# Reordering the first and last steps of a gated-delta decoder layer, with four transfers moved from SyncE's queue to ScalarE's

### What is the reference?

```python
mixed = silu(causal_conv4(W_qkv @ layernorm(x)))        # q, k, v
q, k = l2norm(q), l2norm(k)
for t in tokens:                                        # per head
    state = state * exp(g_t)
    state = state + k_t (beta_t * (v_t - k_t state))^T
    core_t = q_t state
core = rmsnorm(core) * (1 + norm_w) * silu(z)
x = x + core @ W_out.T
x = x + (softmax(ln(x)^T ctx / 16, over the rows) applied to ctx)
x = x + ffn(ln(x), ternary(w1), ternary(w2))            # gelu between
```

### What was edited?

- Step 0: ScalarE makes the first four of the second half's decays after the taps of units 6 and 7 and after the high part of the next step's weights, no longer before them.
- Step 1: VectorE's `finish_decays(1)` stands after `convolve(1, 2)`, no longer ahead of `convolve(1, 1)`. The other steps keep it where it was.
- Step 15: SyncE issues four of the eight transfers of `xinv`; ScalarE issues the other four, between the second and the third silu of z.
- Tail: TensorE computes output units 0 and 1 ahead of the row-norm sums, and 2 and 3 behind them; VectorE adds unit 1 just ahead of tile 2.

```diff
@@ SyncE, step(n)
-                for b in range(QB):
+                for b in range(QB if last else QB // 2):
@@ ScalarE, period
                 inverse_norms(n)
-                if not n.at_least(1):
-                    decays(1, range(EARLY))
                 for u in (6, 7):
                     tap3(n, u)
                 if not n.last():
                     split(n.next())
+                if not n.at_least(1):
+                    decays(1, range(EARLY))
@@ ScalarE, after the last period
-            for u in range(4):
-                silu_z(Step(NK - 1), u)
+            silu_z(Step(NK - 1), 0)
+            silu_z(Step(NK - 1), 1)
+            act.wait_ge(s_xout, 16 * NK)
+            act.wait_ge(s_xfree, 16 * NK)
+            for b in range(QB // 2, QB):
+                for par in range(2):
+                    nc.scalar.dma_start(xinv[b * HALF + par:(b + 1) * HALF:2, :, b * HALF:(b + 1) * HALF],
+                                        scr_x[(NK - 1) % 2, b, par].rearrange("g c t -> c g t")).then_inc(s_xin, 16)
+            silu_z(Step(NK - 1), 2)
+            silu_z(Step(NK - 1), 3)
@@ VectorE, period
                 convolve(n, 2)
                 if two is not None:
                     add_out(two, (0, 1))
+                if n.at_least(1) and not n.at_least(2):
+                    finish_decays(n)
                 inverse_rows(n)
...
-                if not n.last():
-                    finish_decays(n.next())
+                    if not n.last():
+                        finish_decays(n.next())
@@ VectorE, tail
-            add_out(Step(NK - 1), (0, 1), last_bank)
+            add_out(Step(NK - 1), (0,), last_bank)
...
-                if t in (4, 6):
+                if t in (2, 4, 6):
                     add_out(Step(NK - 1), (t // 2,), last_bank)
@@ TensorE, tail
-            project_out(Step(NK - 1), (0,), final=True)
+            project_out(Step(NK - 1), (0, 1), final=True)
...
-            project_out(Step(NK - 1), (1, 2, 3), final=True)
+            project_out(Step(NK - 1), (2, 3), final=True)
```

### What did one profiled run look like?

The page is one execution under the profiler, slowest core; times in us unless marked ns, Lnnn a source line. Parts: engine busy times, 40 slices in busy tenths (PEclk is TensorE's granted clock), DMA queues, the critical chain, the costliest instruction groups (busy, mean ns, idle before and its releaser), DMA issues. The chain is left out here.

```text
span 789.4 us, 16979 instructions
## 1 busy us (share of the span) xinstructions
PE 719.7 (91%) x5330; PEld 584.0 (74%) x5330; DVE 644.6 (82%) x1240; ACT 506.3 (64%) x907; POOL 502.5 (64%) x1024
## 2 busy tenths in 40 slices
PE   5977689999999999999999999999999998785788
PEld 4645368877787878787878787878787877673478
DVE  4858849988898989898989898989898988648783
ACT  3666867676768585858585849495858676123671
POOL 3504878487878787878787878787878773220100
PEclk9989899999999999999999999999999999976979
DMA  3200030203030303020202020212121118100001
GB/s 99 68 0 28 1 93 29 68 1 96 1 93 0 93 7 86 13 80 13 80 16 77 27 67 29 64 33 60 35 59 38 32 39 296 33 1 1 2 0 54
DMA packets 54258, 37.80 MB, mean 48 GB/s; under 512 B 39120, under 2 KB 43472, under 8 KB 53840
## 3 DMA queue, kind: packets, MB, share of 16 engines
q1 hardware_dynamic: 54224, 37.38, 16.3%
HBM read 32.12 MB, written 5.24 MB: 47 GB/s over the span
## 5 line engine op out<-in xcount | busy, mean ns | idle before, releaser
L781 DVE SCALAR_TENSOR_TENSOR arena<-bank,w_tap,arena 128x504 f32<-128x504 f32 (+2 forms) x384 | 254.1, 724 | 30.1 <-ACT arena L485 27.5
L378 POOL TENSOR_TENSOR sub_t<-sub_a,sub_x 128x126 f32<-128x126 f32 (+22 forms) x476 | 181.0, 380 | 85.3 <-DVE sub_a L817 46.8
L380 POOL TENSOR_TENSOR sub_x<-sub_x,sub_t 128x126 f32<-128x126 f32 (+22 forms) x476 | 186.5, 392 | 37.3
L1033 PE MATMUL bank<-x_hi,w_split 128*128 128x512 f32 x512 | 191.7, 423 | 10.2 <-DVE core L866 5.6
L1033 PEld LDWEIGHTS bank<-x_hi,w_split 128*128 128x128 f32 x512 | 98.9, 193 | 47.4 <-DVE arena L781 15.1
L1182 PE MATMUL bank<-w_out,core 128*128 128x256 f32 x512 | 123.5, 391 | 4.4 <-DVE core L866 2.2
L485 ACT ACTIVATE arena<-bank,w_tap 128x512 f32<-128x512 f32 x128 | 85.9, 686 | 43.9 <-PE bank L1033 43.9
L1182 PEld LDWEIGHTS bank<-w_out,core 128*128 128x128 f32 x512 | 97.8, 194 | 20.8 <-DVE attn L875 2.8
L1033 PE MATMUL bank<-x_lo,w_split 128*128 128x512 f32 x256 | 102.0, 399 | 0.0
L1033 PE MATMUL bank<-x_hi,wz_split 128*128 128x512 f32 x256 | 93.6, 418 | 7.5 <-DVE arena L781 6.9
L396 POOL TENSOR_TENSOR sqsum<-sqsum,osq 128x1024 f32<-128x1024 f32 x32 | 76.6, 2393 | 32.8 <-DVE sub_x L744 15.3
(11 more groups left out here) (152 smaller groups left out, 1361.2 us busy)
## 6 DMA issues: line engine op xcount, KB each, us to landing
w_raw<-in_w_qkv SPq DMA_DIRECT2D x16, 512.0 KB, 3.6
w_out<-in_w_out SPq DMA_DIRECT2D x16, 257.0 KB, 3.2
wz_raw<-in_w_z SPq DMA_DIRECT2D x16, 256.0 KB, 2.8
sub_x<-in_eye SPq DMA_DIRECT2D x16, 256.0 KB, 2.7
scr_x<-sub_x SPq DMA_DIRECT2D x16, 256.0 KB, 2.0
xinv<-scr_x SPq DMA_DIRECT2D x128, 32.0 KB, 2.2
arena<-in_w SPq DMA_DIRECT2D x2, 1024.0 KB, 5.5
attn<-in_x SPq DMA_DIRECT2D x2, 512.0 KB, 4.0
```

What stands on the lines that cost most here:

```text
L378: nc.gpsimd.tensor_tensor(sub_t[:, 0:c, 0:r], a_col, x_row, ALU.mult).then_inc(s_sub, 1)
L380: nc.gpsimd.tensor_tensor(sub_x[:, 0:c, s + 1:], sub_x[:, 0:c, s + 1:], sub_t[:, 0:c, 0:r], ALU.subtract).then_inc(s_sub, 1)
L781: ins = nc.vector.scalar_tensor_tensor(out, pre, w_tap[n.slot][:, blk * TAPS + tap:blk * TAPS + tap + 1], out, ALU.mult, ALU.add)
L1033: ins = mm(out, split[:, a, col(kc)], x[:, kc, x_cols], start=(k == 0), stop=(k == len(terms) - 1))
```

### How long did it take before?

| | |
|---|---|
| profiled execution, its own time | 791.2 us |
| its span | 789.4 us |
| mean granted TensorE clock | 0.965 of full speed |
| TensorE matmul busy | 719.7 us, 91% |
| VectorE, ScalarE, GpSimd busy | 82%, 64%, 64% |
| the 16 products of the first solve stage (L1124), step 14, from 613.25 us | 2.05 us |
| the same 16 products, step 15, from 686.16 us | 3.17 us |
| tail: first output unit on TensorE, from 699.51 us (8 products) | 2.83 us |
| tail: row-norm sums on TensorE (L1241), from 702.14 us | 3.41 us |
| tail: second output unit added by VectorE (L875) | 709.21 to 709.90 us |
| tail: first tile scaled (L934) | 710.10 us |

### What was predicted before the run?

The prediction took TensorE to bound the middle. Gains of 3.5, 2.0, 2.0, 1.1 and 0.3 us sum to 8.9 us, less about 0.6 for losses, giving 780.0 us, range 776.0 to 785.5.

### What happened to the run time?

New time over old: 0.9896, so faster.

The changed kernel took 779.47 us (median of 4 runs, 777.80 to 780.54) against 788.48 us for the kernel before (785.94 to 788.88). The ratio is 0.9896, with a 95% interval from 0.9878 to 0.9915: 8.2 us less, and between 6.7 and 9.6. The plain medians differ by 9.0.

The account below looks back on a forecast made before the run.

Parts of the forecast that it names:

- Step 0: taps and split weights ahead of the decays: End of step 0: with taps and split first, both are ready before 62.2, winning 3.5 us of TensorE's 3.76 us wait.
- Step 1: `finish_decays` moved into a wait of VectorE: Step 1: behind convolution 2, finish_decays should fall into VectorE's own wait for the inverse norms, winning 2.0 us.
- The full middle carries the early gain to the end: Middle, bound by TensorE: time won before it should carry through to the end; no separate size given.
- Step 15: four transfers on each of two queues: Step 15, before the solve: four issues per queue need some 2.6 us, not 5.13; the last lands 2.0 us earlier.
- the solve's first 16 products may keep the clock they had in step 14: Step 15's solve: with half the idle time before it, these products take 2.05 us, not 3.17, winning another 1.1 us.
- Tail: output units 0 and 1 ahead of the norm sums: Tail: scaling tile 0 starts about 1.0 us earlier, the later add costs 0.7 us, so 0.3 us is won.
- About 0.6 us taken off for losses: Whole kernel: about 0.6 us subtracted from the summed gain of 8.9 us for what may be lost on the way.

### Why was the prediction right, and where two of its terms were not?

The forecast was 780.0 us, 8.3 less than before: five terms with a sum of 8.9, and 0.6 taken off. Measured were 779.47 us, 9.0 less by the medians and 8.2 by the ratio (0.9896, 0.9878 to 0.9915). The main cause of the outcome is the beginning: with its two edits alone the kernel fell by 6.6 us (ratio 0.9916, 0.9884 to 0.9949), because ScalarE and VectorE no longer held up TensorE with work that could wait. The transfers shared between two queues alone gave 3.6 us (0.9931 to 0.9978), and the tail order alone 1.7 us (0.9965 to 0.9994). By the ratios the parts add up to 11.9 us, more than the 8.2 of the whole, with intervals of 1.2 to 2.6 us to either side on each part. By the medians they are 5.1, 3.8 and 0.7, in sum 9.6 against 9.0.

- **Step 0: taps and split weights ahead of the decays; forecast 3.5 us. Right.** Where TensorE, done with keys and queries, had waited 3.76 us for the next weights, it goes on at once. VectorE's convolution ended at 60.85 us and the split weights were there at 60.97, both ahead of the 62.2 that the forecast named. From TensorE's sums of squares to VectorE's transposition of the diagonal blocks in step 0 it took 19.13 us before and 15.82 after. The stretch depends on the clock too: with the beginning unchanged it took 19.02 to 19.24 us in four executions with the clock at about half from 49 to 55 us, and 17.94 in two with 0.72 there. Both executions with the edit had it at half (15.82 and 15.71 us), so the 3.2 to 3.5 us are of like against like; how much is won when the clock is high was not seen.
- **Step 1: `finish_decays` moved into a wait of VectorE; forecast 2.0 us. Right.** From that transposition to the z projection of step 1 the kernel before took 16.37 us, and 14.31 with the edit, in both kernels that have it: 2.06 us. That the two edits of the beginning gave 3.4 and 2.06 us is read from the traces; only both together were timed.
- **The full middle carries the early gain to the end. Right.** With the beginning alone 5.5 us were won up to step 1's z projection, and the total fell by 6.6 (4.0 to 9.2). Its steps 2 to 15 took 500.92 us, inside the 499.99 to 502.41 of the six executions with the old beginning.
- **Step 15: four transfers on each of two queues; forecast 2.0 us. Right.** From the first issue to the first product it takes 4.66 us, not 7.00: 2.34 us. The eight issues had taken 5.13 us one behind the other, and four and four take 2.80. The forecast let ScalarE's issues start 0.6 us late, at the end of its second silu, and that small step missed: they started 0.06 us after the silu's begin, while it ran. The Trainium skill, "DMA: Bandwidth & Descriptors", section "Issuing engines are not separate DMA queues", says that starting DMAs on several engines "will only save the time on the sequencer it takes to initiate the DMA, which is usually small relative to the DMA itself". The first half agrees: what was won, 2.34 us, is the 2.33 us of issue. The second half agrees for one transfer by itself, 0.6 us of issue against 2.2 to landing at the median; it doesn't carry over to a chain of eight, whose issues one behind the other took 5.13 us.
- **Step 15: "the solve's first 16 products may keep the clock they had in step 14 (2.05 us, not 3.17): another 1.1 us". Missed: nothing in the changed kernel's execution.** The first 16 products took 2.81 us, but the 16 of the next stage then took 2.87 where they had taken 2.50, and from the first product to the last core output it was 13.29 us against 13.30. With the transfers alone it was 13.30 again. In these two, the shorter wait moved the low clock along the chain and did not remove it: the clock was full for the first microsecond and then at half. In the third execution with the short wait, that of the two end edits together, all stages ran at the high clock (2.05 us for the first, 12.36 us in all). The five executions with the long wait took from 13.08 to 14.44 us. So the shorter wait may be worth up to about a microsecond here, but it does not bring it each time, and eight executions are too few for an average.
- **Tail: output units 0 and 1 ahead of the norm sums; forecast 0.3 us. Right in sign, mis-sized: 2.1 us up to the attention's first maximum, 1.7 in the timed runs.** The forecast had the first scaled tile 1.0 us earlier and 0.7 paid back for the later add. It came 2.87 us earlier in the chain, and 0.75 was paid back. The step that failed took the sums at their low-clock duration of 3.41 us: with two units of products in a row ahead of them they took 1.84, in all three executions with the new order. Of what was won at the first scaled tile, 1.57 us are that clock, and the other 1.3 the order. What brings the clock back was not shown by an edit. It isn't time alone: before, TensorE worked without a gap at half the clock from 700.5 us to past 710, through the sums and unit 1; in the changed kernel it was at half from 691.0 to 694.3, and the clock came back while unit 1 ran, ahead of the sums. Of four executions with one unit ahead of the first sums, three had the clock at half through them and one at full; in that one it had come back during unit 0. Dense products ahead of the sums as the cause fit all of these.
- **About 0.6 us taken off for losses.** In the traces the parts sum to 5.4 + 2.3 + 0.0 + 2.1 = 9.8 us, and 9.0 were measured by the medians and 8.2 by the ratio, so 0.8 to 1.6 us were lost or lie in the noise. From the attention's first maximum to the end the new tail order took 65.3, 67.3 and 67.3 us and the old one between 65.7 and 67.5, too wide apart to find it.

Two of the wrong terms cancelled: 1.1 us too much in the solve, and 1.8 too little in the tail. That the total came within about 0.5 us was in part luck.

The profiled pair of executions shows 12.6 us, and most of the 2.81 us between steps 2 and 15 in it (502.37 and 499.56 us) is variation: six executions whose code is the same up to step 14 took from 499.99 to 502.41 us there.

### What carries over to other kernels?

In a program with fixed orders on each engine, look for a wait of the bounding engine, find the engine that ends it, and ask what that engine did just before that nobody needed yet: two such moves, of about 3.4 and 2.06 us in the traces, were kept to the end over a middle in which the bounding engine has no slack. A chain of small transfers on the critical path costs its issues, 0.6 us each here, and half of them can go on another engine's queue once that engine is free. A row of thin matmuls early after a wait can be paid at the low clock, so put dense ones ahead of it where the order allows, and count such a gain from a trace and not in advance; and before a difference between two traces is given to a change, see whether it also lies in stretches that the change doesn't touch.

### What did the runs show of the hardware that was not expected?

**The middle has steps of two lengths, and TensorE's solve starts later in the longer ones.** Every second step, by the start of VectorE's transposition, mostly took either 37.9 us or about 38.3, in one and the same kernel. The start of TensorE's solve in one such step, before (38.34 us), and in the kernel with the norm sums twice, whose code is the same there (37.85 us):

```profile
303.98 2.05 PE L1124 MATMUL bank<-vt,xinv 128*128 128x128 f32 x16 [0.20 <-DMA xinv<-scr_x]
```

```profile
303.50 1.95 PE L1124 MATMUL bank<-vt,xinv 128*128 128x128 f32 x16
```

VectorE's transposition of that step started at 302.70 and 302.58 us, so the solve came 0.36 us later, seen from there, where it waited for the transfers. Seen from that transposition, the solve starts after 0.90 to 0.92 us in most of the short steps, and in the 38.3 us steps after 1.2 to 1.4. The kernel before had three steps of about 38.3 us and one of 38.41 among those from 2 to 14, the changed kernel none in its profiled execution, and the same code as before had none in two others. These four steps are 1.9 of the 2.81 us between the profiled pair. In the kernel before, each of the four had a wait of 0.15 to 0.27 us for the transfers of the inverses. In the kernel with output unit 0 made twice, though, three such steps (10, 12 and 14) show no such wait, so the transfers are not the whole cause, and what puts an execution on one or the other course was not found.

**The clock can fall in a gapless row of matmuls.** With 32 one-column products in a row TensorE was busy in all of the windows, and the granted clock went from 1.00 to 0.89 and then 0.50, so the products behind them ran at half speed. And it can stay down: in the kernel before, TensorE was busy without a gap from 700.5 to 710 us, with 16 one-column products and then those of the output units, and the clock was at half throughout (0.50 or 0.51 in windows of 1.5 to 2 us). After one and the same wait of 2.22 us it was full over the next 5.2 us in the kernel with unit 0 twice, and 0.60 to 0.68 in the seven other executions: the same wait does not always cost the same.

**An engine's queue issues while its last instruction still runs.** In all three kernels with transfers on ScalarE's queue the first was issued 0.06 us after the begin of a silu of 0.60 us. One issue took 0.65 us there at the median, against 0.61 on SyncE's queue.
